# Orders of their own for the first chunk and the last two, and a new steady order, in a fused Mamba and attention layer

**Profile.** The page is one execution under the profiler, slowest core; times in us unless marked ns, Lnnn a source line. Parts: engine busy times, 40 slices in busy tenths (PEclk is TensorE's granted clock), DMA queues, the critical chain, the costliest instruction groups (busy, mean ns, idle before and its releaser), DMA issues. The chain is left out here.

```text
span 2394.9 us, 37640 instructions
## 1 busy us (share of the span) xinstructions
PE 2111.3 (88%) x10944; PEld 1346.1 (56%) x10944; DVE 2070.7 (86%) x2948; ACT 1602.0 (67%) x3895; POOL 895.7 (37%) x1038
## 2 busy tenths in 40 slices
...
GB/s 120 119 160 200 161 186 139 155 191 188 145 171 146 188 186 147 157 166 174 188 133 169 185 166 176 142 159 197 170 152 135 166 198 165 183 163 150 186 151 56
DMA packets 113130, 388.52 MB, mean 162 GB/s; under 512 B 11408, under 2 KB 32272, under 8 KB 94368
## 3 DMA queue, kind: packets, MB, share of 16 engines
...
...
## 5 line engine op out<-in xcount | busy, mean ns | idle before, releaser
L614 DVE TENSOR_TENSOR_SCAN hb<-dA,state,hb 128x512 f32<-128x512 f32 x512 | 672.9, 1314 | 14.8 <-ACT dA L843 3.1
L1044 POOL DMA_DIRECT2D ysum<-dA x256 | 223.9, 892 | 556.6 <-DVE dA L621 507.0
L1028 POOL COPY state<-hb 128x2 f32<-128x2 f32 x256 | 209.7, 819 | 560.5 <-DVE hb L614 560.4
L843 ACT ACTIVATE dA<-dt_sb,amat 128x512 f32<-128x512 f32 x512 | 349.0, 721 | 98.4 <-DMA ysum<-dA 97.0
L949 ACT ACTIVATE probs<-ring,nmax 128x256 f32<-128x256 f32 x512 | 235.9, 478 | 227.0 <-DVE nmax L719 226.8
L1308 PE MATMUL ring<-hT,w 128*128 128x256 f32 (+1 forms) x1536 | 347.9, 382 | 6.6 <-ACT hT L970 6.5
L1308 PEld LDWEIGHTS ring<-hT,w 128*128 128x128 f32 (+1 forms) x1536 | 268.2, 178 | 83.3 <-issue 24.4
L924 ACT ACTIVATE rot<-rot,rnorm 128x64 f32<-128x64 f32 x1024 | 256.4, 339 | 82.7 <-POOL rnorm L1109 80.5
L621 DVE TENSOR_TENSOR dA<-hb,bc 128x1024 f32<-128x1024 f32 x256 | 310.8, 1214 | 0.0
L607 DVE TENSOR_TENSOR hb<-u_sb,bc 128x1024 f32<-128x1024 f32 x256 | 307.4, 1201 | 1.2 <-DMA bc<-bc_rows 1.2
L1109 POOL TENSOR_TENSOR rnorm<-rnorm,powers 128x8 f32<-128x8 f32 x128 | 235.3, 1838 | 23.5 <-POOL rnorm L1106 23.5
...
## 6 DMA issues: line engine op xcount, KB each, us to landing
bc<-bc_rows SPq DMA_DIRECT2D x128, 1024.0 KB, 5.9
ysum<-dA POOLq DMA_DIRECT2D x256, 512.0 KB, 7.0
...
```

The lines of the kernel that those rows point to most:

```text
L614: dve.tensor_tensor_scan(hb[:, k % H_RING, :], dA[:, k % DA_RING, :], hb[:, k % H_RING, :], state[:, k:k + 1], ALU.mult, ALU.add).then_inc ...
L843: act.activation(dA[:, k % DA_RING, :], dt_sb[:, j, :], ACT.Exp, scale=amat[:, n:n + 1]).then_inc(dA_ready.sem, 1)
```

**Timings so far.**

| what | value |
|---|---|
| median of 3 runs | 2378.99 us (2377.95 to 2399.59) |
| the profiled execution's own time | 2396.66 us |
| its span | 2394.9 us |
| PE busy | 2111.3 us (88%) |
| DVE busy | 2070.7 us (86%) |
| ACT busy | 1602.0 us (67%) |
| POOL busy | 895.7 us (37%) |
| mean granted TensorE clock | 0.957 |
| mean DMA rate | 162 GB/s |

**Computes.**

```python
x = L0_attn_x                                   # (1, 4096, 256)
xn = _layernorm(x, axis=-1)
x = x + mamba(xn) + attention_layers(xn)

# mamba, 512 inner channels, 16 states
xz = x @ in_proj_w.T; x_inner, z = split(xz)
x_conv = silu(depthwise_conv4(x_inner) + conv_b)
dt_lr, B, C = split(x_conv @ x_proj_w.T)
dt = softplus(dt_lr @ dt_proj_w.T + dt_proj_b)
dA = exp(dt * A); dBx = (dt * x_conv) * B
h = dA_t * h + dBx_t;  y_t = sum_n(h * C_t)     # over 4096 tokens
y = (y + x_conv * D) * silu(z) @ out_proj_w.T

# attention, two layers, 8 heads of 64, windows of 128
h = shift_token(x); q, k, v = split(h @ wqkv)
q, k = rotary_xpos(l2norm(q) * qs, l2norm(k) * ks)
x = x + local_attention(q, k, v) @ wo           # each window sees itself and the one before
h = layernorm(shift_token(x)) @ w1 + b1; a, g = split(h)
x = x + (a * gelu(g)) @ w2 + b2
```

**Patch.** Each engine has three orders in place of one. The first runs once with c = 0 and holds chunk 0 up to its last attention windows (no +) and what of chunk 1 is started meanwhile (+). The steady order then runs with c = 0 to 5, with items of chunks c, c + 1 (+) and c + 2 (++), and the last order once with c = 6, for chunks 6 and 7, without ++. Nothing is skipped any more. Which items stand in the orders is unchanged in sum, and so are the instructions of each stage; their sequence differs in all of them. One wait is added to the load of y (for `halo_saved` of the next chunk).

```diff
-AHEAD = 2
...
 PE_ORDER = """
-s(7,0) +q(0) s(7,1) +k(0) pT(7,0) pT(7,1) pT(7,2) o(7,0) pT(7,3) o(7,1) o(7,2) o(7,3) +dt(2) +dt(3) +v(0)
-+heads(0) rb(7) +s(0,0) +s(0,1) wo(7) +pT(0,0) +pT(0,1) sh(3) +o(0,0) out(0) +q(1) hT(3) +o(0,1) +pT(0,2)
-h(3,0) h(3,1) h(3,2) h(3,3) +k(1) h(3,4) h(3,5) w2(3) +rb(0) out(1) +pT(0,3) +heads(1) +z(0) +z(1) +z(2)
-+z(3) +o(0,2) +s(1,0) +o(0,3) +s(1,1) +q(2) +k(2) +v(1) +pT(1,0) +pT(1,1) +pT(1,2) +wo(0) +pT(1,3) +o(1,0)
...
+heads(7) s(7,0) s(7,1) +q(0) pT(7,0) pT(7,1) pT(7,2) pT(7,3) +k(0) rb(7) o(7,0) o(7,1) o(7,2) o(7,3) +dt(2)
++v(0) wo(7) +heads(0) +s(0,0) +s(0,1) sh(3) +pT(0,0) +q(1) +pT(0,1) +pT(0,2) +k(1) hT(3) +rb(0) +o(0,0)
+h(3,0) h(3,1) h(3,2) h(3,3) h(3,4) out(0) h(3,5) +o(0,1) +pT(0,3) +dt(3) w2(3) +heads(1) out(1) +z(0) +z(1)
++z(2) +q(2) +s(1,0) +z(3) +s(1,1) +o(0,2) +v(1) +o(0,3) +k(2) +pT(1,0) +pT(1,1) +pT(1,2) +pT(1,3) +o(1,0)
...
 DVE_ORDER = """
-+scan +scan m(7,0) wo(6) m(7,1) m(7,2) m(7,3) +turn(q,0) +turn(k,0) +scan +scan +scan rinv(7) +scan o(7)
-+m(0,0) +m(0,1) +scan wo(7) +m(0,2) gate(1) +m(0,3) stats(3) +scan hn(3) +scan +rinv(0) branch(0) +scan
-+turn(q,1) +scan h(3,0) +dt(1) h(3,1) +start(0) h(3,2) h(3,3) +scan h(3,4) h(3,5) +turn(k,1) +scan +scan
-+scan w2(3) branch(1) +scan ++norm(0) +scan +scan +scan +m(1,0) +m(1,1) +u(1) +m(1,2) +m(1,3) +o(0)
...
+wo(6) +scan m(7,0) m(7,1) m(7,2) m(7,3) +scan +scan rinv(7) +turn(q,0) +turn(k,0) o(7) +scan +scan +scan
+wo(7) +m(0,0) +m(0,1) +m(0,2) +m(0,3) stats(3) +scan +rinv(0) hn(3) +turn(q,1) +turn(k,1) +scan +scan
+gate(1) h(3,0) h(3,1) +scan +scan h(3,2) +scan h(3,3) branch(0) h(3,4) h(3,5) +scan +scan +dt(1) w2(3) +scan
++scan branch(1) +scan +scan +scan +turn(q,2) +m(1,0) +m(1,1) +m(1,2) +m(1,3) +scan +o(0) +start(0) +start(1)
...
 SP_ORDER = """
-+bc(1) +bc(2) y(1) xres(1) +q(1) +bc(3) store(0) +bc(4) +q(2) ++x(0) +bc(5) +w2(0) +k(1) +wol(0) +w1(0)
-store(1) +k(2) ++x(1) +bc(6) +bc(7) +bc(8) +bc(9) +q(3) +k(3) +v(1) +v(2) +wol(1) +v(3) +bc(10) +k(4) +k(5)
-+q(4) +q(5) +bc(11) +bc(12) +k(6) +v(4) +v(5) +bc(13) +bc(14) +q(6) +y(0) +xres(0) +w1(1) +q(7) ++xdbl +v(6)
-+w2(1) +k(7) +bc(15) ++bc(0) +v(7) ++k(0) ++v(0) ++q(0)
...
++bc(1) +bc(2) y(1) +wol(0) +q(1) +k(1) +bc(3) +w1(0) xres(1) +bc(4) +xres(0) +bc(5) +v(1) +v(2) store(0)
+store(1) +k(2) ++x(0) ++x(1) +bc(6) +w2(0) +v(3) +q(2) +q(3) +k(3) +k(4) +bc(7) +q(4) +bc(8) +bc(9) +bc(10)
++bc(11) +bc(12) +q(5) +q(6) +w1(1) +w2(1) +k(5) +k(6) +bc(13) +wol(1) +v(4) +v(5) ++xdbl +y(0) +bc(14)
++bc(15) +v(6) +v(7) +q(7) ++v(0) ++bc(0) +k(7) ++q(0) ++k(0)
...
+PE_FIRST = """
+xnT(0) q(0) xnT(1) k(0) in(0) in(1) conv(0) in(2) in(3) conv(1) conv(2) conv(3) heads(0) xdbl dt(0) dt(1)
+s(0,0) s(0,1) q(1) z(0) z(1) dt(2) z(2) k(1) z(3) heads(1) pT(0,0) pT(0,1) dt(3) s(1,0) s(1,1) pT(0,2)
+pT(0,3) v(0) q(2) o(0,0) o(0,1) k(2) o(0,2) o(0,3) pT(1,0) pT(1,1) rb(0) pT(1,2) pT(1,3) v(1) wo(0) rb(1)
+o(1,0) o(1,1) o(1,2) o(1,3) v(2) wo(1) heads(2) s(2,0) s(2,1) sh(0) pT(2,0) pT(2,1) pT(2,2) q(3) k(3) rb(2)
...
+DVE_FIRST = """
+norm(0) norm(1) xn(0) xn(1) start(0) start(1) turn(q,0) turn(k,0) +norm(0) dt(0) +norm(1) m(0,0) m(0,1)
+m(0,2) m(0,3) u(0) turn(q,1) scan scan scan scan turn(k,1) scan scan scan scan m(1,0) m(1,1) m(1,2) m(1,3)
+rinv(0) dt(1) scan scan scan turn(q,2) scan turn(k,2) o(0) +xn(0) rinv(1) scan scan scan scan o(1) u(1)
+wo(0) wo(1) scan scan m(2,0) m(2,1) m(2,2) m(2,3) stats(0) scan scan hn(0) rinv(2) turn(q,3) scan scan
...
+ACT_FIRST = """
+xnT(0) xnT(1) q(0) in(0) in(1) k(0) in(2) in(3) turn(q,0) turn(k,0) silu(0) silu(1) xdbl heads(0) dt(0)
+dt(1) softplus(0) q(1) e(0,0) e(0,1) e(0,2) e(0,3) dA dA dA k(1) z(0) z(1) dA dA dA dA dA turn(q,1)
+turn(k,1) z(2) z(3) dt(2) heads(1) skip(0) pT(0,0) pT(0,1) dt(3) dA e(1,0) v(0) e(1,1) dA dA q(2) e(1,2) dA
...
+SP_FIRST = """
+x(0) x(1) +x(0) +x(1) k(0) xdbl wol(0) k(1) w2(0) v(0) bc(0) bc(1) q(0) w1(0) q(1) bc(2) bc(3) q(2) bc(4)
+bc(5) bc(6) q(3) q(4) k(2) k(3) bc(7) bc(8) v(1) v(2) v(3) bc(9) bc(10) bc(11) bc(12) k(4) k(5) wol(1) w1(1)
...
+PE_LAST = """
...
++pT(5,2) +rb(5) +o(5,0) +o(5,1) +wo(4) +pT(5,3) +o(5,2) +o(5,3) +heads(6) +wo(5) +s(6,0) +s(6,1) +sh(2)
++q(7) +pT(6,0) +pT(6,1) +k(7) +v(6) +o(6,0) +hT(2) +rb(6) +h(2,0) +pT(6,2) +h(2,1) +pT(6,3) +h(2,2) +h(2,3)
++o(6,1) +heads(7) +h(2,4) +h(2,5) +s(7,0) +s(7,1) +o(6,2) +o(6,3) +v(7) +pT(7,0) +pT(7,1) +pT(7,2) +pT(7,3)
++o(7,0) +rb(7) +o(7,1) +wo(6) +o(7,2) +o(7,3) +wo(7) +sh(3) +w2(2) +hT(3) +h(3,0) +h(3,1) +h(3,2) +h(3,3)
++h(3,4) +out(0) +h(3,5) +w2(3) +out(1)
...
+DVE_LAST = """
...
++h(1,5) +turn(k,5) +scan +scan +scan +w2(1) +m(5,0) +m(5,1) +scan +m(5,2) +m(5,3) +scan +scan +o(4) +rinv(5)
++turn(q,6) +turn(k,6) +scan +o(5) +wo(4) +scan +scan +wo(5) +m(6,0) +m(6,1) +m(6,2) +m(6,3) +stats(2) +scan
++scan +hn(2) +rinv(6) +turn(q,7) +turn(k,7) +scan +h(2,0) +scan +h(2,1) +scan +scan +h(2,2) +h(2,3) +scan
++m(7,0) +m(7,1) +m(7,2) +m(7,3) +scan +h(2,4) +h(2,5) +rinv(7) +o(6) +o(7) +wo(6) +wo(7) +stats(3) +hn(3)
++w2(2) +gate(0) +gate(1) +branch(0) +h(3,0) +h(3,1) +h(3,2) +h(3,3) +h(3,4) +h(3,5) +w2(3) +branch(1)
...
+def passes_of(first, steady, last):
+
+    return [(first, 0), *((steady, c) for c in range(CHUNKS - 2)), (last, CHUNKS - 2)]
...
-    passes = [(c + later, name) for c in range(-AHEAD, CHUNKS) for later, name in order
-              if 0 <= c + later < CHUNKS]
+    passes = [(c + later, name) for order, c in passes_of(PE_FIRST, PE_ORDER, PE_LAST)
+              for later, name in groups_of(order)]
...
     def run_pass(order, of_chunk, c):
 
         for later, name, *args in stages_of(order):
-            if 0 <= c + later < CHUNKS:
-                of_chunk[c + later][name](*args)
+            of_chunk[c + later][name](*args)
...
                     sp.sem_inc(passed, 1)
                     sp.wait_ge(*filled(min(it + 1, CHUNKS - 1), ("conv", j)))
+                    sp.sem_inc(passed, 1)
+                    sp.wait_ge(*halo_saved.at(min(it + 1, CHUNKS - 1), 1))
                     sp.sem_inc(passed, 1)
                     sp.wait_ge(*gated.at(it - 1, j + 1))
...
-        for c in range(-AHEAD, CHUNKS):
-            run_pass(DVE_ORDER, of_chunk, c)
+        for order, c in passes_of(DVE_FIRST, DVE_ORDER, DVE_LAST):
+            run_pass(order, of_chunk, c)
...
```

More of the change, by code:

```diff
@@ L107 @@
[L107 to L111, removed]
@@ L117 @@
[L117 to L121, removed]
+heads(7) e(7,0) e(7,1) e(7,2) e(7,3) +dA +q(0) pT(7,0) pT(7,1) +k(0) rb(7) pT(7,2) pT(7,3) +dA +turn(q,0)
@@ new lines @@
++turn(k,0) +dt(2) +dA +v(0) +heads(0) +dA +e(0,0) +e(0,1) +e(0,2) +e(0,3) last(3) +pT(0,0) +pT(0,1) +q(1)
+hT(3) +k(1) +dA +dA +dA +turn(q,1) +pT(0,2) +dA +dA h(3,0) h(3,1) h(3,2) +dA +rb(0) +turn(k,1) h(3,3) h(3,4)
+h(3,5) +dA +dt(3) +pT(0,3) +dA +heads(1) +dA +softplus(1) +dA +dA +dA +dA +q(2) +z(0) +z(1) +z(2) +z(3) +dA
++e(1,0) +e(1,1) +e(1,2) +e(1,3) +k(2) +v(1) +pT(1,0) +dA +pT(1,1) +pT(1,2) +turn(q,2) +turn(k,2) +dA
++pT(1,3) +heads(2) +rb(1) +v(2) +e(2,0) +last(0) +e(2,1) +pT(2,0) +e(2,2) +e(2,3) +q(3) +dA +pT(2,1)
@@ new lines @@
++last(1) +e(4,2) +e(4,3) +pT(4,0) +turn(k,5) +pT(4,1) +v(4) +dA ++xdbl +heads(5) +dA +dA +pT(4,2) +rb(4)
++x2T(1) +dA +dA +e(5,0) +pT(4,3) +e(5,1) +dA +dA +q(6) +e(5,2) +e(5,3) +pT(5,0) +v(5) +k(6) +pT(5,1)
++pT(5,2) +pT(5,3) +turn(q,6) +turn(k,6) +rb(5) +heads(6) ++dt(0) ++dt(1) +dA +dA +dA +e(6,0) +e(6,1) +e(6,2)
++e(6,3) +v(6) +pT(6,0) +hT(2) +q(7) +k(7) +last(2) +pT(6,1) +dA ++softplus(0) +h(2,0) +h(2,1) +dA +dA
++pT(6,2) +h(2,2) +h(2,3) +h(2,4) +h(2,5) +pT(6,3) +rb(6) +turn(q,7) +turn(k,7) +dA +dA ++dA ++dA +v(7)
@@ new lines @@
+hn(1) turn(q,4) turn(k,4) scan scan scan scan scan scan h(1,0) h(1,1) h(1,2) h(1,3) scan h(1,4) h(1,5)
+turn(q,5) m(4,0) m(4,1) scan turn(k,5) m(4,2) m(4,3) w2(1) scan scan scan scan rinv(4) turn(q,6) turn(k,6)
+m(5,0) m(5,1) +dt(0) m(5,2) m(5,3) scan scan o(4) rinv(5) scan scan scan m(6,0) m(6,1) m(6,2) m(6,3) o(5)
+scan wo(4) wo(5) scan scan rinv(6) stats(2) turn(q,7) hn(2) turn(k,7) scan scan scan h(2,0) h(2,1) o(6) scan
+h(2,2) h(2,3) +u(0) h(2,4) h(2,5) gate(0) scan scan w2(2)
+"""
+ACT_FIRST = """
@@ new lines @@
+xnT(0) xnT(1) q(0) in(0) in(1) k(0) in(2) in(3) turn(q,0) turn(k,0) silu(0) silu(1) xdbl heads(0) dt(0)
+dt(1) softplus(0) q(1) e(0,0) e(0,1) e(0,2) e(0,3) dA dA dA k(1) z(0) z(1) dA dA dA dA dA turn(q,1)
+turn(k,1) z(2) z(3) dt(2) heads(1) skip(0) pT(0,0) pT(0,1) dt(3) dA e(1,0) v(0) e(1,1) dA dA q(2) e(1,2) dA
+pT(0,2) pT(0,3) e(1,3) rb(0) k(2) pT(1,0) pT(1,1) turn(q,2) v(1) dA dA dA dA pT(1,2) pT(1,3) softplus(1)
+rb(1) turn(k,2) dA dA dA dA heads(2) v(2) e(2,0) pT(2,0) e(2,1) e(2,2) e(2,3) dA dA dA q(3) k(3) pT(2,1)
@@ new lines @@
+pT(2,2) hT(0) last(0) rb(2) dA h(0,0) turn(q,3) pT(2,3) turn(k,3) h(0,1) dA dA h(0,2) h(0,3) heads(3) h(0,4)
+h(0,5) v(3) +xnT(0) dA dA dA e(3,0) e(3,1) dA e(3,2) e(3,3) pT(3,0) pT(3,1) pT(3,2) pT(3,3) dA dA +xnT(1)
+rb(3) x2T(0) dA +in(0) +in(1) dA dA dA dA dA +in(2) q(4) k(4) +in(3) skip(1) dA hT(1) dA dA dA dA dA
```

(120 more changed lines are left out.)

120 lines of the change are left out of this document (80 added, 40 removed).

**Outcome.** New time over old: 0.9464, so faster.

The changed kernel takes 2258.0 us (median of 4 runs, 2248.5 to 2260.1) beside 2378.9 us for the kernel before: a ratio of 0.9464 with a 95% interval of 0.9406 to 0.9522, 5.4% faster. The work is the same (10944 TensorE and 2948 VectorE instructions in both). What shrank is the time between them and TensorE's busy time (2111.3 to 2057.7 us), at a higher granted clock (0.957 to 0.980).

What follows compares the result with a forecast made beforehand. The prediction took TensorE and VectorE together to bound the kernel away from its ends. Gains of 14 (start) + 8 (end) + 12 (middle) = 34 us of 2379 gave 2345 us, range 2310 to 2378.

Steps and rivals of the forecast that it cites:

- That VectorE and TensorE bound the middle together: From 300 to 2100 us, TensorE busy 90.5% and VectorE 89.3%, so both together were said to bound the kernel there.
- The middle, 12 us: Middle chunks: orders arranged for later landings put other items ahead of VectorE's 89.2 us of waits; only 12 us counted.
- The start, 14 us: First 180 us: new first order fills the gap in chunk 0's chain; about a third of 40 us gained, 14 us.
- The end, 8 us: Last 115 us: last order draws chunk 7's work forward into the room the missing next chunk leaves; 8 us gained.
- The rival on the slow side: Middle: new steady order places small dependent items worse, costing 45 us, giving 2404 us; chance of over 1% slower 0.07.

**Why the prediction was wrong in the middle and right in kind at the ends.**

**Main cause.** The kernel became 5.4% faster (2378.9 to 2258.0 us, where the prediction had said 2345 and at best 2310) because the new steady order takes 16.6 us out of each of six middle chunks (289.4 to 272.8 us). VectorE does the same 258 us of work in a chunk; its idle time fell from 31.0 to 14.2 us. With the steady orders alone, in the old shape, the kernel was 5.0% faster. The larger part of that comes from where items stand against DMAs: with only the DMA-waiting items and SyncE's order made new in the kernel before, a chunk lasted 279.9 us, 9.5 us less, and the kernel was 2.5% faster. The remaining 6.2 us a chunk (279.9 to 273.7) come from the new order of attention and feed-forward items, and only on top of the first part: that order with the old places of the DMA items and SyncE's old order had chunks of 299.6 us and was 1.2% slower than the kernel before. In the new kernel, moving a few of VectorE's DMA-waiting items by one to three scans, most of them forward, and one item on TensorE with them, lengthened a chunk by 22.0 us and gave all of the gain back (0.9984 of before); SyncE's old order alone lengthened it by 11.6 us.

**That VectorE and TensorE bound the middle together: right as a reading, wrong as a limit.** Both were about 90% busy, and the prediction took from it that removing VectorE's waits would find TensorE in the way. But TensorE had 27.4 us of idle time a chunk, and part of it was an echo of VectorE's stops. One such echo in the kernel before: VectorE stands 3.0 us for ysum until 856.13, so it writes oT, the input of a product with wo, late, at 864.30 to 864.98, and TensorE stands 3.8 us and starts that product at 865.08:

```profile
856.32 1.89 PE L1279 MATMUL ring<-wo,oT 128*128 128x256 f32 x8
865.08 3.75 PE L1279 MATMUL ring<-wo,oT 128*128 128x256 f32 x8 [3.78 <-issue]
```

The waits of TensorE that ended with a result of VectorE came to 73.2 us in the middle 1800 us before and to 28.7 us after, of some 170 and 121 us that it stood idle. In this sum are 22.1 and 4.1 us ahead of wo, for which the view names no releaser (`issue`); each of them ends 0.1 us after VectorE has written oT. How many of the others are echoes of DMA waits wasn't taken apart. TensorE's idle time fell to 18.4 us a chunk, and its busy time too, from 262.0 to 254.4 us, at a higher granted clock (0.97 to 0.99 in these 1800 us). Two engines that wait for each other don't cap each other at their present busy share.

**The middle, 12 us: this is the step that failed.** The prediction read VectorE's waits for ysum, x and the output store (43.9, 24.7 and 20.6 us in 1800 us) and expected the new orders to put other work ahead of them. Of these 89.2 us it counted 12, because TensorE was as full. The middle gave 99.6 us in six chunks. The mis-sized term is the DMA waits: their items and SyncE's order alone gave 57 us (six times 9.5). A second term stood at nothing, the gain from the order of the attention and feed-forward items, which gave another 37 us (six times 6.2) on top. In the changed kernel the three waits are gone, and VectorE's waits for other engines halved (78.7 to 37.6 us in 1800). Two waits grew: for B and C (1.0 to 31.3 us) and for TensorE's output product (4.6 to 18.6 us). The whole of the three waits, 14.3 us a chunk, would have been the better estimate, though no exact one: taking them away gave 9.5 us a chunk in the old kernel, and putting 15.8 us of such waits into the new one cost 22.0.

**The start, 14 us: right in kind, too small.** The prediction had the new first order fill the gap of the first chunk at the price of a longer chain ahead of its scans. With the first and last orders alone chunk 1 started 21.4 us sooner. In the changed kernel it starts 19.1 us sooner (331.2 to 312.1), but the steady orders alone already bring 11.8 us of that. VectorE has 6.2 us of work between 20 and 50 us where it had 0.4, and the scans start 7.3 us later (56.7 to 64.0), the price of the products put into the chain; the first chunk is then 26.4 us shorter.

**The end, 8 us: right in kind, too small.** The prediction had the last order draw chunk 7's work forward into the room of the missing next chunk. With the first and last orders alone, the scans of the last chunk took 13.6 us less, and what follows the last scan stayed the same, 53.1 against 53.6 us: the gain is in the work drawn forward, and the closing chain on TensorE is as long as it was. In all, the first and last orders alone gave 1.3% (0.6 to 1.9%, 15 to 45 us), where the two terms had said 22 us. That the sum fits better than its terms is partly luck: the middle chunks of that run were 10.7 us longer.

**The rival on the slow side** (a steady order that places rotations, row maxima and exponentials worse, 2404 us) didn't come about: VectorE's waits for the row maxima's scores fell from 7.7 to 1.7 us and those for the squares of q and k from 20.0 to 0.5 us. A steady order can be that much worse, though for another reason: with the old places of the DMA items and SyncE's old order a kernel took 1.2% more than before.
